# Expert stage: first product turned with its weight streamed per tile, second product in three rounded passes, six buffers for gathered rows

## The edit

The hidden product is turned: pieces of the weight are stationary and the turned rows move, 128 columns at a time, so that the hidden values come out already turned, and the eight turns of a tile and their two copies are gone. The first weight is no longer kept in SBUF for all experts; SyncE streams the 1 MB of each tile's expert into a ring of three buffers once the routing is known. The second product runs in three float32r passes (high x high, high x low, low x high). For that ScalarE rounds the tile's slice of the second weight and VectorE takes the difference, for every tile, and Silu is run twice over each half, once rounded and once in full, with a difference by VectorE. Rows are gathered into six buffers in place of four. Two semaphores are named anew.

```diff
-    RING = 4
+    RING = 6
...
-        w1a, w2a = sb("w1a", [P, E8 * KD, H]), sb("w2a", [P, E8 * HB, D])
+        W1_RING = 3
+        w1r, w2a = sb("w1r", [P, W1_RING, KD, H]), sb("w2a", [P, E8 * HB, D])
+        w2s = [sb(f"w2_{n}", [P, 2, HB, D], F32R) for n in ("hi", "lo")]
+        hs = [sb(f"hT_{n}", [P, 2, HB, P], F32R) for n in ("hi", "lo")]
+        PASSES = ((0, 0), (0, 1), (1, 0))
...
@@ SyncE
-                    load(sp, w1a[:, e * KD:(e + 1) * KD, :], rows(W1[e]), w_in)
                     load(sp, w2a[:, e * HB:(e + 1) * HB, :], rows(W2[e]), w_in)
+                sp.wait_ge(*indexed.at(0, 1))
+                for i in range(N):
+                    e = sp.value_load(texp[0:1, i:i + 1], min_val=0, max_val=E8 - 1)
+                    if i >= W1_RING:
+                        sp.wait_ge(*bk.full(f"a{i - W1_RING}_1", 0))
+                    sp.dma_start(w1r[:, i % W1_RING], W1[ds(e, 1)].rearrange("a (k p) n -> p (a k) n", p=P)).then_inc(w1_in[i % W1_RING].sem, 16)
...
@@ TensorE
-                        for k in range(KD):
-                            ins = pe.matmul(g.bk(half), xT[:, i % 2, k, :],
-                                            w1a[:, ds(e * KD + k, 1), half * CH:(half + 1) * CH].rearrange("p a n -> p (a n)"),
-                                            start=k == 0, stop=k == KD - 1)
-                        ins.then_inc(bk.fill(f"a{i}_{half}"), 1)
-
-                def turn_hidden(i):
-                    for half in range(2):
-                        pe.wait_ge(*bk.read(f"a{i}_{half}", 0))
-                        pe.wait_ge(*bk.free(f"h{i}_{half}", 0))
                         for f in range(HB // 2):
                             at = half * CH + f * P
-                            ins = pe.transpose(g.bk(2 + half)[:, f * P:(f + 1) * P], h[:, i % 2, at:at + P], g.ident[:])
-                        ins.then_inc(bk.fill(f"h{i}_{half}"), 1)
...
+                            for k in range(KD):
+                                ins = pe.matmul(out[:, f * P:(f + 1) * P], w1r[:, i % W1_RING, k, at:at + P], xT[:, i % 2, k, :],
+                                                start=k == 0, stop=k == KD - 1)
+                        ins.then_inc(bk.fill(f"a{i}_{half}"), 1)
...
-                        ins = pe.matmul(g.bk(4 + i % 2)[:, 0:D], hT[:, i % 2, f, :],
-                                        w2a[:, ds(e * HB + f, 1), :].rearrange("p a n -> p (a n)"), start=f == 0, stop=f == HB - 1)
+                            pe.wait_ge(*h_lo.at(0, 2 * i + f // (HB // 2) + 1))
+                        for p, (sh, sw) in enumerate(PASSES):
+                            ins = pe.matmul(g.bk(4 + i % 2)[:, 0:D], hs[sh][:, i % 2, f, :], w2s[sw][:, i % 2, f, :],
+                                            start=f == 0 and p == 0, stop=f == HB - 1 and p == len(PASSES) - 1)
...
                 for i in range(N + 1):
-                    if i < N:
-                        e = pe.value_load(texp[0:1, i:i + 1], min_val=0, max_val=E8 - 1)
-                        hidden(i, e)
                     if i + 1 < N:
                         turn_rows(i + 1)
+                    if i < N:
+                        hidden(i)
                     if i:
-                        output(i - 1, last)
-                    if i < N:
-                        turn_hidden(i)
-                        last = e
+                        output(i - 1)
...
@@ ScalarE
+                    if i + 1 < N:
+                        rows_out(i + 1)
+                    e = act.value_load(texp[0:1, i:i + 1], min_val=0, max_val=E8 - 1)
+                    if i >= 2:
+                        act.wait_ge(*bk.full(f"y{i - 2}", 0))
+                    act.activation(w2s[0][:, i % 2], w2a[:, ds(e * HB, HB), :], ACT.Copy).then_inc(w2_hi.sem, 1)
                     for half in range(2):
...
-                        act.activation(h[:, i % 2, half * CH:(half + 1) * CH], g.bk(half), ACT.Silu).then_inc(bk.release(f"a{i}_{half}"), 1)
...
-                    act.activation(hT[:, i % 2, 0:HB // 2, :], g.bk(2).rearrange("p (f s) -> p f s", s=P), ACT.Copy).then_inc(bk.release(f"h{i}_0"), 1)
+                        act.activation(hs[0][:, i % 2, at, :], src, ACT.Silu)
+                        act.activation(hT[:, i % 2, at, :], src, ACT.Silu).then_inc(bk.release(f"a{i}_{half}"), 1)
...
@@ VectorE
+                def weights_low(i):
+                    e = dve.value_load(texp[0:1, i:i + 1], min_val=0, max_val=E8 - 1)
+                    dve.wait_ge(*w2_hi.at(0, i + 1))
+                    dve.tensor_tensor(w2s[1][:, i % 2], w2a[:, ds(e * HB, HB), :], f32(w2s[0][:, i % 2]), ALU.subtract).then_inc(w2_lo.sem, 1)
+                    return e
+
+                def hidden_low(i, half):
+                    at = slice(half * (HB // 2), (half + 1) * (HB // 2))
+                    dve.wait_ge(*bk.read(f"a{i}_{half}", 0))
+                    dve.tensor_tensor(hs[1][:, i % 2, at, :], hT[:, i % 2, at, :], f32(hs[0][:, i % 2, at, :]), ALU.subtract).then_inc(h_lo.sem, 1)
...
+                    if i < N:
+                        now = weights_low(i)
+                        hidden_low(i, 0)
+                        hidden_low(i, 1)
                     if i:
                         weighted(i - 1, last)
```

More of the change, by code:

```diff
@@ L331, in stage_l0_attn @@
         small_in, wo_in = g.ev("gains_loaded", 32), g.ev("wout_loaded", 16)
-        block_in = [g.ev(f"block_loaded{f}", 16 * 3) for f in range(HB)]
+        block_in = [g.ev(f"raw_loaded{f}", 16 * 3) for f in range(HB)]
         w_hi, w_lo, gain_made = g.ev("w_hi_made", HB), g.ev("w_lo_made", HB), g.ev("gain_made", 1)
@@ L2159, in stage_l1_ffn @@
         sb = lambda n, s, dt=F32: g.sb(ctx, n, s, dt)
-        w1a, w2a = sb("w1a", [P, E8 * KD, H]), sb("w2a", [P, E8 * HB, D])
+        W1_RING = 3
[3 more added lines that the diff above has]
+        PASSES = ((0, 0), (0, 1), (1, 0))
+        f32 = lambda t: t.bitcast(F32)
         gm, bt, rws = sb("gm", [P, KD]), sb("bt_", [P, KD]), sb("rws", [P, KD, E8])
@@ L2182, in stage_l1_ffn @@
         xs, xT = sb("xs", [P, RING, MOE_ROW]), sb("xT", [P, 2, KD, P])
-        h, hT = sb("h", [P, 2, H]), sb("hT", [P, 2, HB, P])
+        h, hT = sb("h", [P, 2 * H]), zT[:].rearrange("p a k n -> p (a k n)").rearrange("p (a f n) -> p a f n", a=2, n=P)
         ys = sb("ys", [P, 2, D])
         beaten = zT[:].rearrange("p a k n -> p (a k n)")[:, 0:NT * E8 * E8].rearrange("p (t j i) -> p t j i", t=NT, j=E8)
-        row_hot = h[:].rearrange("p a n -> p (a n)").bitcast(BF16).rearrange("p (n q) -> p n q", q=P)
-        flat_hT = hT[:].rearrange("p a f n -> p (a f n)").bitcast(BF16)
+        row_hot = h[:].bitcast(BF16).rearrange("p (n q) -> p n q", q=P)
+        flat_hT = zT[:].rearrange("p a k n -> p (a k n)").bitcast(BF16)
         tile_val = flat_hT[:, 0:2 * R * N].rearrange("p (n a i) -> p n a i", a=2, i=N)
@@ L2195, in stage_l1_ffn @@
         for i in range(N + 1):
-            if i < N:
-                fills += [(f"a{i}_0", 0), (f"a{i}_1", 1)]
             if i + 1 < N:
                 fills += [(f"x{i + 1}", 6 + (i + 1) % 2)]
+            if i < N:
+                fills += [(f"a{i}_0", 2 * (i % 2)), (f"a{i}_1", 2 * (i % 2) + 1)]
             if i:
                 fills += [(f"y{i - 1}", 4 + (i - 1) % 2)]
-            if i < N:
-                fills += [(f"h{i}_0", 2), (f"h{i}_1", 3)]
         bk = Banks(g, fills)
-        first_in, w_in, stored = g.ev("w_loaded", 16 * 3), g.ev("expert_loaded", 32 * E8), g.ev("x_stored", 16)
+        first_in, w_in, stored = g.ev("w_loaded", 16 * 3), g.ev("expert_loaded", 16 * E8), g.ev("x_stored", 16)
         g.ev_bn = g.ev("bn_stats_done", 1)
@@ L2215, in stage_l1_ffn @@
         y_added = g.ev("y_added", 16 * N)
+        w1_in = [g.ev(f"raw_loaded{r}", 16 * len(range(r, N, W1_RING))) for r in range(W1_RING)]
+        w2_hi, w2_lo, h_lo = g.ev("w_hi_made", N), g.ev("w_lo_made", N), g.ev("g_lo_made", 2 * N)
         wide = lambda a: a.unsqueeze(2).broadcast_to([P, NT, E8])
@@ L2288, in turn_rows, with hidden @@
                     ins.then_inc(bk.fill(f"x{i}"), 1)
-                def hidden(i, e):
+                def hidden(i):
                     pe.wait_ge(*bk.read(f"x{i}", 0))
+                    pe.wait_ge(*w1_in[i % W1_RING].at(0, 16 * (i // W1_RING + 1)))
                     for half in range(2):
+                        out = g.bk(2 * (i % 2) + half)
                         pe.wait_ge(*bk.free(f"a{i}_{half}", 0))
-                        for k in range(KD):
-                            ins = pe.matmul(g.bk(half), xT[:, i % 2, k, :],
-                                            w1a[:, ds(e * KD + k, 1), half * CH:(half + 1) * CH].rearrange("p a n -> p (a n)"),
-                                            start=k == 0, stop=k == KD - 1)
-                        ins.then_inc(bk.fill(f"a{i}_{half}"), 1)
@@ L2309, in output @@
-                def output(i, e):
+                            for k in range(KD):
```

(44 more changed lines are left out.)

## The program it belongs to

```python
def _L1_ffn_ref(x, gamma, beta, router_w, W1, W2):
    # x [2, 1024, 256], W1 [8, 256, 1024], W2 [8, 1024, 256]
    ...
    xn = (x - mu) * jax.lax.rsqrt(var + EPS) * gamma + beta
    logits = jnp.einsum('btd,ed->bte', xn, router_w)
    probs = jax.nn.softmax(logits / TEMP, axis=-1)
    w, idx = jax.lax.top_k(probs, K)
    wdense = jnp.sum(jax.nn.one_hot(idx, E, dtype=w.dtype) * w[..., None], axis=-2)
    h = jax.nn.silu(jnp.einsum('btd,edf->betf', xn, W1))
    y = jnp.einsum('betf,efd->betd', h, W2)
    out = jnp.einsum('bte,betd->btd', wdense, y)
    return out + res
```

## The kernel as it stood

| what | value |
|---|---|
| time, median of 3 runs | 3401.33 us |
| span of the profiled execution | 3399.2 us |
| TensorE busy over the span | 3002.1 us (88%) |
| stretch 2240 to 2320 us, in the tile loop: TensorE busy | 80.00 of 80.00 us |
| the same stretch: ScalarE, VectorE, GpSimd busy | 24.88, 11.75, 25.74 us |
| the same stretch: granted TensorE clock, DMA share | 1.00, 0.21 (34 GB/s) |
| first and last hidden matmul start (line 2295) | 2106.5 and 2412.6 us |
| ScalarE, one Silu of 128 x 512 out of PSUM (line 2395) | 597 ns |
| ScalarE, rounding copy of a weight 128 x 1024 (line 1243, another stage) | 1058 ns |
| VectorE, rounding difference of a weight 128 x 1024 (line 1304, another stage) | 1224 ns |
| weight loads of the stage, 1 MB each, issue to landing | 13.8 us (w1a), 12.8 us (w2a), eight of each in flight together |

### One profiled run, no edit

The page is one execution under the profiler, slowest core; times in us unless marked ns, Lnnn a source line. Parts: engine busy times, 40 slices in busy tenths (PEclk is TensorE's granted clock), DMA queues, the critical chain, the costliest instruction groups (busy, mean ns, idle before and its releaser), DMA issues. The chain is left out here.

```text
span 3399.2 us, 47089 instructions
## 1 busy us (share of the span) xinstructions
PE 3002.1 (88%) x17554; PEld 1930.5 (57%) x17554; DVE 1799.6 (53%) x2965; ACT 1368.2 (40%) x2304; POOL 1139.2 (34%) x995
## 2 busy tenths in 40 slices
PE   7779999999999979999988795999687878899877
PEld 6645555555555438888874564766465565344345
DVE  6656565565655654224229654111256758666565
ACT  3334444444444434324323462333232635355554
POOL 0126565665666650000006331333133413121232
PEclk9889999999999989999999896999898899799989
DMA  1100000000000001111100107221200100000000
GB/s 56 53 1 1 1 1 1 1 1 1 1 1 1 1 15 57 50 32 56 50 23 0 35 1 254 34 35 32 53 2 7 28 7 10 2 1 1 1 29 29
DMA packets 108641, 81.89 MB, mean 24 GB/s; under 512 B 22283, under 2 KB 102181, under 8 KB 108421
## 3 DMA queue, kind: packets, MB, share of 16 engines
q1 hardware_dynamic: 94693, 65.15, 6.3%
q0 software_dynamic: 7488, 9.48, 1.7%
q10 hardware_dynamic: 6240, 4.26, 0.4%
HBM read 68.31 MB, written 11.47 MB: 23 GB/s over the span
## 5 line engine op out<-in xcount | busy, mean ns | idle before, releaser
L787 POOL TENSOR_TENSOR acc<-acc,pf 128x512 f32<-128x512 f32 (+1 forms) x448 | 564.0, 1281 | 255.2 <-ACT pf L914 255.2
L971 DVE TENSOR_REDUCE mxa<-ps 128x1 f32<-128x512 f32 x512 | 327.0, 680 | 229.9 <-PE ps L833 227.9
L914 ACT ACTIVATE pf<-ps 128x512 f32<-128x512 f32 x512 | 277.9, 595 | 318.8 <-PE ps L808 293.4
L821 PE MATMUL ps<-pf,v 128*64 128x512 f32 (+1 forms) x1152 | 311.6, 619 | 0.0
L3635 ACT ACTIVATE pT<-ps 128x1024 f32<-128x1024 f32 (+1 forms) x192 | 154.1, 811 | 130.4 <-PE ps L3553 129.8
L3647 DVE TENSOR_REDUCE mx<-ps 128x2 f32<-128x1024 f32 (+1 forms) x192 | 174.8, 950 | 42.4 <-PE ps L3540 36.7
L1168 POOL TENSOR_TENSOR x<-x,ys 128x256 f32<-128x256 f32 x16 | 11.8, 738 | 509.0 <-DVE ys L1373 509.0
L833 PE MATMUL ps<-kH,qH 64*128 64x512 f32 x512 | 158.1, 442 | 23.7 <-DVE mc L979 18.5
L1786 POOL TENSOR_TENSOR e<-e,sm 128x1232 f32<-128x1232 f32 x48 | 107.9, 2247 | 174.6 <-DVE sm L2050 174.6
L2495 DVE TENSOR_SCALAR ys<-ps,xs 128x256 f32<-128x256 f32 x39 | 18.9, 484 | 251.4 <-PE ps L2314 251.4
L811 PE MATMUL ps<-qH,kH 64*128 64x512 f32 (+1 forms) x576 | 144.3, 475 | 1.5 <-ACT pf L914 0.8
(11 more groups left out here) (554 smaller groups left out, 6959.6 us busy)
## 6 DMA issues: line engine op xcount, KB each, us to landing
w_raw<-in_c_h SPq DMA_DIRECT2D x32, 512.0 KB, 4.0
w1a<-in_f_w SPq DMA_DIRECT2D x8, 1024.0 KB, 13.8
w2a<-in_f_w SPq DMA_DIRECT2D x8, 1024.0 KB, 12.8
w_raw<-in_c_w SPq DMA_DIRECT2D x32, 128.0 KB, 2.2
x<-in_x SPq DMA_DIRECT2D x1, 2048.0 KB, 8.4
moe_rows<-rowbuf ACTq DMA_DIRECT2D x4, 512.0 KB, 10.4
moe_acc<-x ACTq DMA_DIRECT2D x1, 2048.0 KB, 13.1
x<-moe_acc SPq DMA_DIRECT2D x1, 2048.0 KB, 8.2
```

The costliest lines, as they stand in the source:

```text
L787: pool.tensor_tensor(now[0:r, :], now[0:r, :], pf[0:r, n % RING, a, :], ALU.add).then_inc(added.sem, 1)
L821: ins = pe.matmul(g.bk(3)[SIDE[a], :], v[0:r, u // 2 % 2, t, u % 2 * P + a * HD:u % 2 * P + (a + 1) * HD], pf[0:r, n % RING, a, :], start= ...
L914: act.activation(pf[0:r, n % RING, a, :], g.bk(bk.bank[f"s{n}_{a}"])[0:r, :], ACT.Exp, bias=bias)\
L971: dve.tensor_reduce(mxa[:, q % 2, half, a, j:j + 1], g.bk(4 + a), AXX, ALU.max).then_inc(bk.release(f"m{q}_{i}_{a}"), 1)
```

## Measured

Change in run time: -1.6%.

The changed kernel takes 3346.02 us (median of four executions) against 3401.82 us for the kernel before, measured beside it: a ratio of 0.9835, with a 95% interval of 0.9819 to 0.9851, 1.65% faster. One of the four ran at a mean granted clock of 0.723 and took 3882.35 us, and the ratio and its interval leave it out (the other three took 3344.68 to 3346.68 us). The profiled execution has a span of 3345.0 us, 54.2 us shorter than that of before.

The account below looks back on a forecast made before the run. The spacing of TensorE's own instructions was taken to bound the tile loop: 0.94 us less a tile, 36 us over 39 tiles. With 3 us added at the start, 3401 - 36 + 3 = 3368 us, 8 times in 10 between 3354 and 3396.

Parts of the forecast that it names:

- TensorE alone sets the period: Tile loop: TensorE never waits, so its own instruction spacing sets the period, 7.99 us for 39 tiles before the change.
- The removed turns, 0.88 us: Tile loop, TensorE: the change takes away the eight turns, 0.88 us from their start to the next tile.
- ScalarE is busy 4.7 us (forecast at 5.2): Tile loop, off the path: ScalarE's weight rounding, four Silu passes and rows take about 5.2 us a tile, under 7.05.
- VectorE 4.0 (4.2): Tile loop, off the path: VectorE takes about 4.2 us a tile, which fits under 7.05.
- The output in 24 rounded matmuls, forecast at 2.9 us: Tile loop, TensorE: 24 rounded output matmuls of 256 columns start 0.12 us apart, 2.9 us a tile.
- The turned hidden product, forecast at 3.9 us: Tile loop, TensorE: 32 records of 128 columns with 128 rows of weight, 0.122 us each, 3.9 us.
- the turns of gathered rows: Tile loop, TensorE: turning the gathered rows takes 0.25 us a tile.
- the tile was put at 7.05 us: Tile loop, TensorE: output, hidden product and turned rows make 7.05 us, 0.94 less than 7.99.
- The start, +3 us: Start of the tile loop: the first tile waits for its streamed weight until routing is known, adding 3 us.
- The rival, scattered additions slowed to 9 us by the streamed weight: Tile loop: chained scatters take 9 us, set the period, and the kernel ends about 3443 us; slower given 0.15.

## Looking back

### Why the prediction was right on the direction and too small by two fifths

**The main cause of the 1.65% gain** is the work of TensorE per tile. TensorE ran without a gap in the steady part of the tile loop before and after, and its period fell from 7.99 to 6.67 us, 39 times: 51.5 of the 54.2 us by which the profiled span is shorter. Two parts carry it. With the turned product alone, output in plain float32, the period was 7.25 us and the kernel took 3373.7 us. With the three rounded passes alone it was 7.40 us and 3383.0 us. The savings per tile, 0.74 and 0.59 us, add up to the whole, 1.32.

**That TensorE alone sets the period** was right. Between the measured kernels ScalarE's busy share went from 31% to 70% and VectorE's from 15% to 60% with no wait of TensorE in the loop from 2120 us on. Per tile of 6.67 us ScalarE is busy 4.7 us (forecast at 5.2) and VectorE 4.0 (4.2).

**The removed turns, 0.88 us,** were right: the kernel with the three rounded passes alone, which kept them, needed 0.87 us for them (2248.67 to 2249.54).

**The output in 24 rounded matmuls, forecast at 2.9 us,** was right: 2.88.

**The turned hidden product, forecast at 3.9 us, is the step that failed: it takes 3.57.** Turning costs 0.13 us over the old form (3.44), and not the 0.46 that 3.9 would have meant. The forecast read a group of eight float32 records of another stage, started at 2479.80 with the next group at 2480.78, and divided 0.98 us by eight. But the distance to the next group also holds the step into other matmuls, which is 0.20 us and not 0.11 (the last of the eight starts at 2480.58). The group's own length says it better: 1.06 us less the last record's 0.28 is 0.78 us for seven spacings, 0.112 us each, and that is what the 32 records showed. Smaller than that, the turns of gathered rows were put at 0.25 us and take 0.22. Together the tile was put at 7.05 us and takes 6.67: 0.38 us, 39 times, 15 us of the 22 us by which 3368 was too high, and 13 of these 15 are the hidden product. Another 3.7 us came from stages whose code is unchanged, 0.9 from before the stage, and 1.4 in the loop lies outside the steady state.

What sets 0.112 us was found with half the rows moving (64 columns, half of the hidden values left out): the product stayed 3.68 us long, against 3.74, and the period 6.66. So the moving columns do not set it. Nor does the mere succession of records, as 32 float32 records with stationary pieces of only 32 columns start 0.032 us apart in another stage (2480.78 to 2481.79 us of the kernel before). What is left is the load of 128 x 128 float32 weights; with it goes that the weight loads are busy 80.00 of 80 us in the changed kernel's loop and were 55.73 before. The Trainium skill, TensorE: Matmul & The Clock Gate, section "Back-to-back issue gap", says that in a stream of loads and matmuls the spacing comes from both, and gives about 81 ns for 128 moving columns; the spacing measured here in float32 is 112 ns, and the measurement decides. The Trainium skill, on the same page, section "LDWEIGHTS (loading the stationary operand)" puts the load at the stationary columns over 1.2, in nanoseconds, which gives an estimate of 107 ns for 128. The 112 ns of this trace are near it.

**The start, +3 us,** was right: the first hidden matmul comes 9.3 us behind the indices and not 6.6. With the first weight loaded ahead of the routing it came after 6.0.

**The rival, scattered additions slowed to 9 us by the streamed weight,** did not happen: they land in 3.8 us in both kernels. With the three rounded passes alone they did land later, in 5.2 us and 8.2 at most, and TensorE's period stayed 7.40 us, the sum of its own instructions. With six buffers the streamed weight costs the steady loop nothing: without it (three weight buffers loaded once and used by all tiles) the period stayed 6.66 us and the kernel took 3347.1 us.

**What the prediction did not see is that the two more buffers are a condition of the gain.** It looked for DMA trouble in the scatters, and the trouble was in the gathers, whose landing rose from 2.8 to 6.5 us: 1.8 us of that go with the streamed weight (4.7 without it), and about 1.9 with a longer issue on GpSimd. With four buffers and the rest of the change kept, the kernel took 3437.8 us, slower than before the change; TensorE waited 55.8 us for gathered rows and its granted clock in the loop fell from 1.00 to 0.89, and its busy time there rose from 262.3 to 295.1 us. With four buffers and no stream it took 3375.3 us and waited 25.7 us.

### What to carry to other kernels

Where one engine runs without a gap, sum its own spacings, and take a spacing from inside a group of equal records (length less one record, over the number less one), never from the distance to the next group. Here a float32 record with 128 x 128 stationary weights cost 0.11 us with 128 moving columns and with 64, so turning the product the other way round cost 0.13 us a tile and saved the 0.88 us of turns behind it. And when a loop gets faster, count again how far ahead each prefetch really goes, in instructions of the issuing engine: what had slack at 8 us with the DMA 0.21 busy stalled at 6.7 us beside 1 MB of other traffic a tile, and two more buffers were worth 92 us.

### What the runs showed of the hardware

**GpSimd's issue of a gather is held up while a long VectorE difference that started first runs.** Timeline of GpSimd and VectorE in the changed kernel, two tiles:

```profile
2218.02 0.99 POOL L2263 DMA_INDIRECT xs<-moe_rows,take  x1 [0.30 <-issue]
2218.05 2.29 DVE L2505 TENSOR_TENSOR w_lo<-w2a,w_hi 128x2048 fp32r<-128x2048 f32 x1 [2.72 <-ACT w_hi L2398]
...
2251.02 2.29 DVE L2505 TENSOR_TENSOR w_lo<-w2a,w_hi 128x2048 fp32r<-128x2048 f32 x1 [2.38 <-ACT w_hi L2398]
2251.34 2.84 POOL L2263 DMA_INDIRECT xs<-moe_rows,take  x1 [0.30 <-issue]
```

In the first tile the gather starts 0.03 us ahead of the long difference and takes 0.99 us. In the second it starts 0.32 us behind it, and ends at 2254.18, 0.87 us after the difference has ended at 2253.31. The median issue is 2.83 us in the changed kernel, and the same without the streamed weight; with the turned product alone, which has no such difference, the mean is 0.99. With the rounded passes alone the difference starts behind the gather (2241.63 and 2241.15) and the gather again takes 0.99. The kernel with four buffers and no stream has both cases side by side:

```profile
2228.63 2.29 DVE L2502 TENSOR_TENSOR w_lo<-w2a,w_hi 128x2048 fp32r<-128x2048 f32 x1 [2.38 <-ACT w_hi L2395]
2228.95 2.84 POOL L2259 DMA_INDIRECT xs<-moe_rows,take  x1 [0.30 <-issue]
...
2235.61 0.99 POOL L2259 DMA_INDIRECT xs<-moe_rows,take  x1 [0.30 <-issue]
...
2236.88 2.29 DVE L2502 TENSOR_TENSOR w_lo<-w2a,w_hi 128x2048 fp32r<-128x2048 f32 x1 [3.97 <-ACT w_hi L2395]
```

Of its 35 gathers from 2115 to 2400 us, 17 overlap no such difference and take 0.99 us. Another starts 0.03 us ahead of one and takes 0.99 us too. The other 17 start 0.08 to 1.42 us behind one, take 1.74 to 3.08 us, and all end 0.86 or 0.87 us after the difference does. No run changed this alone, so the cause is read from the traces. The Trainium skill, SBUF — State Buffer, section "Who interferes with whom", says that a VectorE instruction with two SBUF inputs contends with a GpSimd instruction that reads SBUF, and that the order of issue decides which of two contenders blocks. The gathers agree; the difference itself takes 2.29 us in either order, so it is never seen to be blocked. The Trainium skill infers in the same section that such a difference leaves DMA issue alone. Here the issue is longer whenever the difference starts first, and the measurement decides.

**Stages whose code is unchanged differed by up to 9.5 us.** From the next stage to the end they took 961.0 us in the changed kernel, 964.7 before, 968.0 without the stream and 970.5 with half the columns. Summed over pieces of 10 us, the time for which the granted clock was at its lower level (1.2 and not 2.4 GHz) in that stretch was 177 us, 179, 196 and 198. So the two larger ones go with a clock that stayed down longer; for the 3.7 us between before and after it explains 1 us at most, and the rest of those stays open. So a gain of 3 us in one stage, as that of the weight loaded ahead of the routing, did not show in the totals here, and it did in the traces cut at common events.
